# Latent attention: the K normalisation moved ahead of one maxima reduction in VectorE's order

**Profile.** The page is one execution under the profiler, slowest core; times in us unless marked ns, Lnnn a source line. Parts: engine busy times, 40 slices in busy tenths (PEclk is TensorE's granted clock), DMA queues, the critical chain, the costliest instruction groups (busy, mean ns, idle before and its releaser), DMA issues. The chain is left out here.

```text
span 1543.3 us, 19760 instructions
## 1 busy us (share of the span) xinstructions
PE 1307.3 (85%) x7007; PEld 573.2 (37%) x7007; DVE 845.6 (55%) x1386; ACT 688.3 (45%) x1153; POOL 502.1 (33%) x471
## 2 busy tenths in 40 slices
PE   5779687659956699999999999999949976777998
PEld 2224232238952233333333333333336752222443
DVE  3767676363344566666665666566364434632654
ACT  3354434512225256655665666565333433354222
POOL 0013201166620144553554445455316750010000
PEclk9999899869977899999999999999979987797999
DMA  8600410349531000000000000000041132000330
GB/s 217 239 1 0 108 20 1 114 138 379 211 96 61 0 1 1 1 0 1 1 1 1 1 1 1 1 1 1 1 146 45 53 92 92 0 1 1 90 91 14
DMA packets 44267, 85.73 MB, mean 56 GB/s; under 512 B 7646, under 2 KB 27230, under 8 KB 43422
## 3 DMA queue, kind: packets, MB, share of 16 engines
q1 hardware_dynamic: 30124, 70.44, 14.0%
q0 software_dynamic: 4544, 9.32, 2.2%
q10 hardware_dynamic: 9504, 4.72, 1.1%
HBM read 76.56 MB, written 11.04 MB: 57 GB/s over the span
## 5 line engine op out<-in xcount | busy, mean ns | idle before, releaser
L2456 ACT ACTIVATE a_prob<-a_TP 128x512 f32<-128x512 f32 x256 | 138.9, 595 | 121.0 <-PE a_TP L2287 119.2
L2541 DVE TENSOR_REDUCE a_lat<-a_SP 128x2 f32<-128x1024 f32 x128 | 155.7, 1217 | 59.1 <-PE a_SP L2256 59.1
L2652 POOL TENSOR_TENSOR a_acc<-a_prob 128x512 f32<-128x512 f32 x64 | 79.8, 1269 | 251.6 <-ACT a_prob L2456 251.6
L2283 PE MATMUL a_TP<-a_qn,a_kn 64*128 64x512 f32 x512 | 148.0, 641 | 2.9 <-ACT a_prob L2456 2.9
L2298 PE MATMUL a_MS<-a_prob,a_V 128*64 128x512 f32 x512 | 122.7, 599 | 0.2 <-ACT a_prob L2456 0.2
L3109 DVE TENSOR_REDUCE a_nm<-a_A 128x8 bf16<-128x616 f32 x84 | 67.0, 797 | 48.7 <-PE a_A L2829 48.6
L3287 POOL TENSOR_TENSOR a_on<-a_osb,a_rden 128x512 f32<-128x512 f32 x9 | 11.5, 1273 | 241.9 <-ACT a_osb L3001 241.9
L2661 POOL TENSOR_TENSOR a_acc<-a_acc,a_prob 128x512 f32<-128x512 f32 x64 | 79.8, 1268 | 18.4 <-ACT a_prob L2456 18.4
L2656 POOL TENSOR_TENSOR a_acc<-a_acc,a_prob 77x512 f32<-77x512 f32 x64 | 80.3, 1274 | 0.0
L2283 PEld LDWEIGHTS a_TP<-a_qn,a_kn 64*128 64x128 f32 x512 | 40.6, 185 | 105.2 <-issue 75.4
L2456 ACT ACTIVATE a_prob<-a_TP,a_rowneg 77x512 f32<-77x512 f32 x64 | 40.2, 677 | 72.2 <-PE a_TP L2287 72.2
(11 more groups left out here) (493 smaller groups left out, 2857.2 us busy)
## 6 DMA issues: line engine op xcount, KB each, us to landing
ring_w<-in_F_w SPq DMA_DIRECT2D x64, 512.0 KB, 9.2
f_wide<-weight_rows SPq DMA_DIRECT2D x24, 256.0 KB, 5.5
a_maskT<-in_maskT SPq DMA_DIRECT2D x1, 2304.0 KB
a_biasT<-in_biasT SPq DMA_DIRECT2D x1, 2304.0 KB
f_b<-in_F_b SPq DMA_DIRECT2D x1, 2048.0 KB
token_rows<-f_xtok ACTq DMA_DIRECT2D x8, 256.0 KB, 6.0
a_biasQ<-in_biasQ SPq DMA_DIRECT2D x3, 616.0 KB, 6.9
ring_w<-expert_rows SPq DMA_DIRECT2D x6, 256.0 KB, 7.0
```

The costliest lines, as they stand in the source:

```text
L2283: nc.tensor.matmul(TP[0:n, h, :], keys(h), qn[half(h), r % 4, :], start=True, stop=False)
L2456: nc.scalar.activation(prob[0:n, 2 * k + h, :], TP[0:n, h, :], ACT.Exp, bias=rowneg[0:n, b:b + 1] if k == 0 else 0.0).then_inc(p_ready, 1)
L2541: nc.vector.tensor_reduce(lat[:, g % 2, 2 * u:2 * u + 2], SP[:, :, :], AX.X, ALU.max, negate=True).then_inc(s_used, 1)
L2652: nc.gpsimd.tensor_tensor(acc[:, h, :], prob[:, 2 + h, :], prob[:, 4 + h, :], ALU.add).then_inc(added, 1)
```

**Timings so far.**

| | before |
|---|---|
| time, median of 3 runs | 1547.35 us |
| profiled execution, its time | 1545.38 us |
| profiled execution, its span | 1543.3 us |
| TensorE (PE) busy | 1307.3 us, 85% |
| VectorE (DVE) busy | 845.6 us, 55% |
| ScalarE (ACT) busy | 688.3 us, 45% |
| GpSimd (POOL) busy | 502.1 us, 33% |
| first and last maxima reduction start | 533.1 and 1087.9 us |

**Computes.**

```python
xn = layernorm(x, ln_x_g, ln_x_b)
ln = layernorm(latents, ln_l_g, ln_l_b)
q = (ln @ Wq).reshape(b, m, h, d).transpose(0, 2, 1, 3)
kv = jnp.concatenate([xn @ Wkv, ln @ Wkv], axis=1)
...
qn = rmsnorm(q, qn_g) * scale
kn = rmsnorm(k, kn_g)
sim = jnp.einsum('bhid,bhjd->bhij', qn, kn)
...
attn = jax.nn.softmax(sim.astype(jnp.float32), axis=-1).astype(sim.dtype)
out = jnp.einsum('bhij,bhjd->bhid', attn, v)
...
return out @ Wout + bout
```

**Change tried.** In VectorE's program of each round, `norm_k(r + 3)` goes ahead of `reduce(r + 2, 0)` instead of behind it. Nothing else is changed.

```diff
                         norm_q(r + 3)
                     if r + 1 < R:
                         shift(r + 1)
+                    if r + 3 < R:
+                        norm_k(r + 3)
                     if r + 2 < R:
                         reduce(r + 2, 0)
-                    if r + 3 < R:
-                        norm_k(r + 3)
                     add_last(r)
                 normalise(R - 1)
```

**Outcome.** New time over old: 1.0069, so slower.

| | before | after |
|---|---|---|
| time, median of 18 runs each | 1552.86 us | 1563.22 us |
| ratio | | 1.0069, 95% interval 1.0048 to 1.0091 |
| profiled execution, its time | 1545.38 us | 1560.97 us |
| profiled execution, its span | 1543.3 us | 1558.9 us |
| TensorE busy | 1307.3 us | 1319.1 us |

The kernel became slower by 0.69%, which is 10.7 us of 1552.86 (interval 7.5 to 14.1 us); the two medians lie 10.4 us apart. More runs of the kernel before put its median 5.5 us above the one of the first three.

A forecast was written before the change was run, and what follows sets the result against it. The prediction took TensorE to bound the rounds, busy 98.57 of 100 us. A matmul 0.45 us late in each of 29 rounds made 13 us of loss, for a forecast of 1560.5 us, range 1552 to 1567.

The forecast's parts named there:

- TensorE bounds these rounds and has no idle time to absorb a delay: In the rounds where the change acts, TensorE is busy 98.57 of 100 us, VectorE 62.59; no idle time elsewhere.
- The reduction is just in time, with at most 0.17 us to spare: Reduction of round r + 2 ends at 808.11 us; the next maxima's weight load, released by it, follows at 808.28.
- The normalisation fills no idle time, since the maxima had been ready before the shift, and puts the reduction back by 0.66 us: Between shift and reduction, K normalisation holds VectorE 0.66 us while VectorE isn't waiting; the reduction would end at 808.77 us.
- The matmul comes 0.45 us late: Maxima's weight load 0.6 us later, about half its 0.21 us lead given up; matmul 0.45 us late (0.4 to 0.55).
- The last additions keep their start: VectorE's last additions still start at 808.68 us, since both orders put the same two instructions ahead of them.
- The sums give back 0.05 us at most: The sums after the last additions don't come earlier and may give back 0.05 us at most.
- The earlier K isn't waited for: Normalised K comes 1.1 us earlier, but the path doesn't wait for it; its bank is written again only next round.
- The strongest way to a time that isn't slower: Reduction's spare time and weight loads' lead absorb the wait, earlier K frees its users: about 1546 us; no separate chance given.
- the forecast loss of 13.15 us: Over the whole kernel, 29 rounds x 0.45 us, given in the prediction as 13 us.
- The chances: For the whole kernel: 0.03 for faster by over 1%, 0.61 for within 1%, 0.36 for slower by over 1%.

**Why the kernel is slower, and what the prediction had right.**

The main cause: in each of 29 rounds, moving the K normalisation ahead of the maxima reduction makes that reduction end 0.66 us later, and TensorE, which is the engine that bounds these rounds, needs the two banks that it reads. 0.33 us of the delay are absorbed and 0.34 us are lost, so a round takes 17.44 us instead of 17.10: 9.82 us between the first and the last round. The kernel's medians lie 10.4 us apart, with an interval of 7.5 to 14.1 us. The cause was shown by taking the delay away, by dosing it, and by taking away TensorE's need of the banks at that time. With the K normalisation one place further ahead, in VectorE's idle time before the shift, a round took 17.10 us. With a quarter of it between shift and reduction and the rest behind the last additions, 17.10; with three quarters, 17.30. With the products with V issued ahead of the maxima, so that TensorE asks for the banks about 2 us later, both orders of VectorE took the same 17.36 us, 0.26 us more than before for a reason of TensorE's own order.

Point by point:

- "TensorE bounds these rounds and has no idle time to absorb a delay": right. The delay of the maxima's matmul, 0.33 us, is found again at the matmul of the sums (0.34 us) and in the length of the round (0.34 us).
- "The reduction is just in time, with at most 0.17 us to spare": right. The spare time was 0.12 us: in the changed kernel the weight load starts 0.05 us after the end of the reduction, and before it started 0.17 us after it.
- "The normalisation fills no idle time, since the maxima had been ready before the shift, and puts the reduction back by 0.66 us": right, to the hundredth of a microsecond.
- "The matmul comes 0.45 us late": this is the step that was mis-sized; it was 0.33 us. The prediction put the weight load 0.11 us after the reduction, and it came 0.05 us after it. And it let the weight load give up only half of its 0.21 us of lead, while it gave up all of it: in the changed kernel both start at 818.73 us. 0.66 - 0.12 - 0.21 = 0.33 us. By the prediction's own two terms (0.6 us late, half of 0.21 given up) the matmul would even come 0.5 us late, not 0.45. The sum was therefore 13 us where the rounds showed 9.82 and the medians 10.4.
- "The last additions keep their start": right, they start 2.13 us after the shift in both kernels. "The sums give back 0.05 us at most": they gave back nothing. The additions ended 0.42 us earlier after the shift than before, which the prediction didn't foresee, but the matmul of the sums had not waited for them.
- "The earlier K isn't waited for": right. With K still earlier, and with K complete only behind the additions, the length of a round followed the reduction alone.
- The strongest way to a time that isn't slower, that spare time and lead absorb the wait and the earlier K frees its users: half of it happened. They absorbed 0.33 of 0.66 us, and the earlier K brought nothing.
- The predicted 1560.5 us lay 2.7 us under the measured 1563.22, by two deviations that partly cancel, which is luck: the forecast loss of 13.15 us was 2.8 us above the 10.4 between the medians, and the kernel before was taken at 1547.35 us, where 18 runs give 1552.86, 5.5 us more. The chances put most weight on a change within 1%, which it was.

**What to carry to other kernels.**

An engine that is busy little over half of the time can still hold up the whole kernel: what counts is whether the bounding engine needs exactly the instruction that is pushed back, and how long before the need it ends. Measure that reserve from three times: the end of the producer, the start of the weight load that waits for it, and the start of the matmul. Subtract all of it, the lead of the weight load included, before multiplying by the rounds: here the matmul moved only when the whole lead of 0.21 us was used up. An instruction that nobody needs soon is free in a place where its engine waits anyway, as ahead of the shift here (0.93 us idle, 0.66 us needed), and not behind that place, in front of the producer of a bank.

**What the runs showed that was not expected.**

VectorE's two last additions and GpSimd's cast of K slow each other down. In the kernel before they ran together: the additions took 1.70 us, and the cast 1.01. This is the cast in the timeline of the kernel before, 0.15 us behind the start of the additions:

```profile
808.83 1.01 POOL L2641 CAST a_knb<-a_kn 128x512 bf16<-128x512 f32 x1 [0.97 <-DVE a_kn L2512]
```

In the changed kernel the cast runs beside the reduction instead, which its timeline shows from 817.46 to 818.68 us:

```profile
817.71 0.61 POOL L2641 CAST a_knb<-a_kn 128x512 bf16<-128x512 f32 x1
```

The additions took 1.28 us and the cast 0.61, each about 0.4 us less, and the reduction, which reads PSUM, was as long as ever. Over 29 rounds this is 12 us of VectorE's busy time (845.6 to 833.6) and 12 of GpSimd's (502.1 to 490.2), and the kernel gained nothing by it, since the matmul of the sums was not held up by the additions in either. In the kernel before it was near to it, as the additions end at 810.38 us and the weight load of the sums waits for them:

```profile
810.43 0.29 PEld L2307 LDWEIGHTS a_MS<-a_acc,a_ones 128*64 128x64 f32 x4 [0.57 <-DVE a_acc L2563]
```

Its matmul follows 0.14 us later, at 810.57, where in the changed kernel the lead is 0.43 us (820.39 to 820.82). The matmul starts at the same distance behind the products with V in both (1.76 and 1.77 us), so the additions had used up most of the weight load's lead, and 0.14 us of it was left.

Of the two additions of before, the first took 0.68 us and the second, which starts while the cast runs, 1.10; in the changed kernel both took 0.68. With K ahead of the shift the cast began 0.23 us ahead of the additions: it kept its 0.62 us, and now the first addition was the long one, 0.93 us, beside 0.68 for the second. The Trainium skill, in SBUF — State Buffer, section Who interferes with whom, says that a VectorE instruction with two SBUF inputs contends with a GpSimd instruction that reads SBUF, that the order in which the two are issued decides who blocks, and that on trn2 a tensor_reduce never contends. The traces agree: behind the first addition the cast was 0.4 us longer and held up the second addition in its turn, ahead of the additions it kept its length, and beside the reduction neither was longer.

TensorE's order has a price of its own. With two float32 products with V between the scores and the bf16 maxima, a round took 0.26 us more than with the maxima directly behind the scores, with no wait on the reduction or the additions in the profile. The starts of TensorE's matmuls in the two rounds tell where: from the scores' last matmuls to what follows them 0.31 us instead of 0.21, from the products with V to what follows them 1.87 instead of 1.76, and from the sums to the next scores 1.01 instead of 0.96, together 0.26 us. Why these changes from one kind of matmul to the next take longer was not tried.
